# The first three steps of a tokeniser, attention and expert kernel in a sequence of their own

**Profile.** One profiled execution on the slowest core, in us unless ns is written; L12 is line 12 of the kernel. 1 busy time (PEld: TensorE's weight loads), 2 busy tenths in 40 slices (PEclk: granted clock), 3 DMA queues, 4 the chain that ended last, 5 costly groups with the idle time before them and its releaser, 6 DMA issues.

```text
span 578.2 us, 17445 instructions
## 1 busy us (share of the span) xinstructions
PE 480.1 (83%) x4393; PEld 395.6 (68%) x4393; DVE 420.4 (73%) x1588; ACT 348.5 (60%) x910; POOL 382.3 (66%) x766
## 2 busy tenths in 40 slices
PE   5378899999999999999999999999887418777750
PEld 5266678878777888877788887778665307566640
DVE  3556777888888888888888888888785436666650
ACT  1223777777777777777777777777657206554530
POOL 4111556777677777777777777777768415777774
PEclk9578999999999999999999999999899658887875
DMA  3044444455444444443344444334331146555530
GB/s 82 12 113 136 121 146 138 117 165 146 123 121 119 118 122 131 136 125 117 111 124 118 131 130 134 110 107 119 105 89 32 45 129 179 160 147 158 145 91 15
DMA packets 67456, 67.44 MB, mean 117 GB/s; under 512 B 35139, under 2 KB 58447, under 8 KB 67410
## 3 DMA queue, kind: packets, MB, share of 16 engines
q1 hardware_dynamic: 60498, 53.92, 33.5%
q0 software_dynamic: 6336, 12.47, 6.6%
q10 hardware_dynamic: 576, 0.53, 0.3%
HBM read 40.46 MB, written 26.48 MB: 116 GB/s over the span
## 4 chain that ended last, share of the span: by engine, by line
PE 49%; DVE 13%; issue 11%; ACT 8%; DMA 7%; POOL 4%; DVEq 3%; SPq 2%; ACTq 1%; POOLq 0%
PE ps L1021 12%; PE ps L1040 6%; PE ps L1047 3%; PE ps L1078 3%; PE ps L1066 3%; PE ps L1064 3%; DMA out_dram<-y,tile_in 3%; DVE rest L778 3%; ACT P L570 2%; PE ps L1130 2%; DVEq L304 2%; PE ps L1115 2%; PE ps L1150 2%; PE ps L1062 2%; POOL out_dram L555 2%
## 5 line engine op out<-in xcount | busy, mean ns | idle before, releaser
L745 DVE TENSOR_REDUCE nmax<-ps 126x3 f32<-126x378 f32 x256 | 137.0, 545 | 21.4 <-PE ps L1066 20.5
L570 ACT ACTIVATE P<-ps 126x378 f32<-126x378 f32 x256 | 122.8, 483 | 47.9 <-PE ps L1080 46.9
L478 POOL TENSOR_SCALAR_AFFINE_SELECT P<-P 126x252 f32<-126x252 f32 x256 | 102.1, 417 | 66.9 <-ACT P L570 54.0
L555 POOL DMA_INDIRECT out_dram<-y,tile_in x70 | 69.2, 989 | 35.9 <-DVE y L984 19.8
L1021 PE MATMUL ps<-tok_w_sb,xT 128*126 128x128 f32 x640 | 87.3, 288 | 2.2 <-DMA tok_b_sb<-in_L_tok_b_dram 1.8
L1021 PEld LDWEIGHTS ps<-tok_w_sb,xT 128*126 128x126 f32 x640 | 81.8, 203 | 2.9 <-DMA tok_b_sb<-in_L_tok_b_dram 2.2
L528 POOL DMA_INDIRECT bins<-rec,slot x64 | 67.2, 1050 | 21.9 <-issue 13.2
L1078 PE MATMUL ps<-Q,K 99*126 99x252 bf16 x256 | 74.0, 290 | 4.1 <-ACT P L570 2.2
L1066 PE MATMUL ps<-causal,ident_bf 126*126 126x252 bf16 x256 | 70.2, 274 | 0.0
L1064 PE MATMUL ps<-K,Q 96*126 96x252 bf16 x256 | 70.1, 274 | 0.0
L1062 PE MATMUL ps<-K,Q 96*126 96x126 bf16 x256 | 58.8, 230 | 7.5 <-DVE nmax L745 3.8
(11 more groups left out here) (163 smaller groups left out, 1239.1 us busy)
## 6 DMA issues: line engine op xcount, KB each, us to landing
splits<-parts SPq DMA_DIRECT2D x96, 126.0 KB, 2.3
Q<-splits SPq DMA_DIRECT2D x96, 126.0 KB
K<-splits SPq DMA_DIRECT2D x96, 126.0 KB
tile_in<-bins SPq DMA_DIRECT2D x70, 129.0 KB, 2.1
xt<-in_x_dram SPq DMA_DIRECT2D x32, 128.0 KB, 2.8
out_dram<-y,tile_in POOLq DMA_INDIRECT x70, 2.4
experts<-in_L_ffn_W_dram SPq DMA_DIRECT2D x2, 512.0 KB
bins<-rec,slot POOLq DMA_INDIRECT x64, 3.1
```

The source lines that it names most:

```text
L478: g.affine_select(out=diag, in_=diag, compare_op=ALU.is_ge, fill=0.0, base=0, pattern=[[0, 2], [1, HALF]], channel_multiplier=-1).then_inc ...
L555: g.indirect_dma_start(out.rearrange("b t u -> (b t) u"), bass.IndirectOffsetOnAxis(ap=tile_in[:, t.r % RING, IDCOL:REC].bitcast(I32), axi ...
L570: a.activation(P[0:HALF, hd, :], ps[0:HALF, TRN + hd % 2, 0:TRI], ACT.Exp).then_inc(exp_sb, 1)
L745: v.tensor_reduce(nmax[0:HALF, b.r % 2, :, 0, hd], ps[0:HALF, NAT + hd % 2, 0:TRI].rearrange("p (c s) -> p c s", c=3), AX.X, ALU.max, nega ...
```

**Old kernel.**

- median of three runs: 579.33 us
- the profiled execution's own time: 580.0 us
- its span in the profile: 578.2 us
- PE busy (TensorE matmuls): 480.1 us, 83%
- DVE busy (VectorE): 420.4 us, 73%
- POOL busy (GpSimd): 382.3 us, 66%
- ACT busy (ScalarE): 348.5 us, 60%
- share of PE in the chain that ended last: 49%
- granted clock of TensorE, 20 to 32 us: 0.50 of full
- granted clock of TensorE, 80 to 100 us: 1.00

**Reference program.**

```python
# x: 32 sequences of 256 tokens, 128 features; all float32
h = window5(x) @ W_tok + b_tok              # 5 taps: 252 tokens a sequence
n = layernorm(h)                            # no weights
xn = layernorm(n) * gamma + beta
q, k, v = split(xn @ w_qkv)                 # 8 heads of 16
att = softmax(causal(q @ k.T / 4)) @ v
h = h + (att @ w_out + b_out + n)
t = layernorm(h)
p = softmax(t @ Wr + br)                    # 8 experts, the best one is taken
e = argmax(p)
out = h + max(p) * (relu(t @ W1[e] + b1[e]) @ W2[e] + b2[e])
```

**Patch.** Steps 0, 1 and 2 leave the common sequence of each engine for one of their own, in which the works of the new rows come first and the eight score turns of step 2 come last; z of rows 1 and 2 is made in the step of its token statistics. The rows of ones in K are set once, half by VectorE and half by GpSimd, ahead of the first loads' arrival. The folding of the biases is cut in three pieces, which TensorE does between the works of row 1. The addition of the output bias to a row's base moves, in all steps, from the last turn of its step to turn 4 of the next.

```diff
--- before.py
+++ after.py
@@ -187,6 +187,7 @@
         loads, tokeniser_in = sem("loads"), sem("tokeniser_in")
         s_ident, s_fill = sem("s_ident"), sem("s_fill")
         s_const = sem("s_const")
+        s_ones = sem("s_ones")
         s_chain = sem("s_chain")
         s_setup_pe = sem("s_setup_pe")
         s_setup = sem("s_setup")
@@ -282,6 +283,10 @@
 
             return bass.AP(a.tensor, a.offset, [list(a.ap[0]), [T, 2], [1, HALF]])
 
+        def filling(i):
+
+            return isinstance(i.k, int) and i.n < 3
+
         def pipeline(eng, step):
 
 
@@ -467,7 +472,9 @@
             link(g.tensor_copy(token[:], token_i[:]))
             g.tensor_copy(tile_no[:], tile_no_i[:]).then_inc(s_const, 1)
 
+            g.memset(K[ROWS:MROWS, 2:4], 1.0).then_inc(s_ones, 1)
             pool.wait_ge(s_const, 1)
+            pool.wait_ge(s_ones, 2)
 
             def keep_causal(b, hd):
 
@@ -543,8 +550,8 @@
                     if hd == 7:
                         if u.live():
                             norm_factor2(u)
-                        if i.live():
-                            add_bias(i)
+                    if hd == 4 and i.lag(1).live():
+                        add_bias(i.lag(1))
 
             pipeline(pool, step)
 
@@ -654,6 +661,14 @@
 
             def step(i):
                 s, b, u, r = i.lag(3), i.lag(4), i.lag(5), i.lag(6)
+                if filling(i):
+                    xT_copy(i.lag(-1))
+                    if i.n > 0:
+                        second_parts(i.lag(1))
+                        v_copy(i.lag(1))
+                    residual(i)
+                    zT_copy(i)
+                    return qk_copy(i)
                 for hd in range(HEADS):
                     if hd == 2:
                         if u.live():
@@ -712,6 +727,7 @@
             dve.wait_ge(s_fill, 4)
 
             v.memset(V[:, :, :, :, HD:HD + 1], 1.0).then_inc(s_fill, 1)
+            v.memset(K[ROWS:MROWS, 0:2], 1.0).then_inc(s_ones, 1)
 
             dve.wait_ge(loads, 16 * 7)
             for n in range(2):
@@ -725,13 +741,17 @@
             v.tensor_scalar(w_v[:], w_qkv_sb[:, 2 * D:3 * D], gamma_sb[:, 0:1], None, ALU.mult)
             dve.wait_ge(tokeniser_in, 32)
 
-            def fold_biases():
+            def qkv_bias():
                 dve.wait_ge(s_ptail, 1)
                 v.tensor_scalar(qk_bias[:, 0:1], ps[:, 4, 0:1], scale, None, ALU.mult)
                 v.tensor_copy(qk_bias[:, 1:2], ps[:, 4, 1:2])
                 v.tensor_copy(v_bias[:], ps[:, 4, 2:3]).then_inc(s_setup_pe, 1)
+
+            def out_bias_row():
                 dve.wait_ge(s_ptail, 2)
                 v.tensor_tensor(o_bias_row[:], ps[0:1, 5, 0:D], b_out_sb[:], ALU.add).then_inc(s_setup_pe, 1)
+
+            def out_bias():
                 dve.wait_ge(s_ptail, 3)
                 v.tensor_copy(o_bias[:, 0, :], ps[:, 4, 0:D])
                 v.tensor_copy(o_bias[:, 1, :], ps[:, 4, 0:D]).then_inc(s_setup, 1)
@@ -912,16 +932,21 @@
                             stage(b, *rest_of)
 
                 t = i.lag(-1)
+                if filling(i):
+                    if i.n == 0:
+                        turn((normalise, i, 0), (normalise, i, 1))
+                    turn((third_parts, j), (tokens, t), (token_stats, t), (token_moments, t))
+                    if i.n < 2:
+                        turn((normalise, t, 0), (normalise, t, 1))
+                    turn((first_rest, i))
+                    for hd in range(HEADS):
+                        turn((row_max, n, hd))
+                    return turn((second_max, n), (max_part1, n), (max_part2, n))
                 turn((row_max, n, 0), (third_parts, j), (exp_sum, q), (record_gate, q))
                 turn((row_max, n, 1))
                 turn((row_max, n, 2), (positions, q), (own_position, q))
                 turn((slot_sum, q), (row_max, n, 3), (slot_number, q), (normalise, i, 0), (normalise, i, 1))
                 turn((prob_sums, u), (divide, u), (row_max, n, 4))
-                if isinstance(i.k, int) and i.n < 2:
-
-                    v.memset(K[ROWS:MROWS, 2 * i.n:2 * i.n + 2], 1.0).then_inc(s_fill, 1)
-                if isinstance(i.k, int) and i.n == 0:
-                    fold_biases()
                 turn((tokens, t), (row_max, n, 5), (record_id, r), (token_stats, t))
                 turn((token_moments, t), (row_max, n, 6), (logit_bias, r), (logit_max, r))
                 turn((residual, u), (logit_diff, r), (row_max, n, 7), (hits, r), (residual_stats, u), (first_hit, r),
@@ -930,6 +955,9 @@
             tokens(Row(0, 0))
             token_stats(Row(0, 0))
             token_moments(Row(0, 0))
+            qkv_bias()
+            out_bias_row()
+            out_bias()
             pipeline(dve, step)
 
 
@@ -989,16 +1017,21 @@
         @block.tensor
         def _(pe):
             mm, tp = nc.tensor.matmul, nc.tensor.transpose
-            def fold_biases():
+            def fold_qkv_bias():
 
                 pe.wait_ge(loads, 16 * 7)
                 pe.wait_ge(s_setup_pe, 3)
                 pe.wait_ge(s_const, 1)
+                pe.wait_ge(s_ones, 2)
                 mm(ps[:, 4, 0:1], w_raw[:, 0, :], beta_sb[:], start=True, stop=True)
                 mm(ps[:, 4, 1:2], w_raw[:, 1, :], beta_sb[:], start=True, stop=True)
                 mm(ps[:, 4, 2:3], w_qkv_sb[:, 2 * D:3 * D], beta_sb[:], start=True, stop=True).then_inc(s_ptail, 1)
+
+            def fold_out_bias():
                 pe.wait_ge(s_setup_pe, 4)
                 mm(ps[0:1, 5, 0:D], v_bias[:], w_out_sb[:], start=True, stop=True).then_inc(s_ptail, 1)
+
+            def spread_out_bias():
                 pe.wait_ge(s_setup_pe, 5)
                 mm(ps[:, 4, 0:D], ones_row[:], o_bias_row[:], start=True, stop=True).then_inc(s_ptail, 1)
                 pe.wait_ge(s_setup, 1)
@@ -1171,9 +1204,30 @@
             pe.wait_ge(tokeniser_in, 32)
             conv(Row(0, 0), 0)
             conv(Row(0, 0), 1)
+            fold_qkv_bias()
+
+            def fill_step(i):
+
+                j, n, t = i.lag(1), i.lag(2), i.lag(-1)
+                x_transpose(t)
+                if j.live():
+                    project_v(j)
+                if i.n == 0:
+                    fold_out_bias()
+                conv(t, 0)
+                if i.n == 0:
+                    spread_out_bias()
+                conv(t, 1)
+                z_transpose(i)
+                project_qk(i)
+                for hd in range(HEADS):
+                    if n.live():
+                        scores(n, hd)
 
             def step(i):
                 j, n, s, b, u, r, q = i.lag(1), i.lag(2), i.lag(3), i.lag(4), i.lag(5), i.lag(6), i.lag(7)
+                if filling(i):
+                    return fill_step(i)
                 for hd in range(HEADS):
                     if hd == 2 and s.live():
                         max_transpose(s)
@@ -1185,8 +1239,6 @@
                         logits(r)
                     if n.live():
                         scores(n, hd)
-                    if hd == 5 and isinstance(i.k, int) and i.n == 0:
-                        fold_biases()
                     if hd == 1:
                         if u.live():
                             values(u, 1)
```

**After the run.** The kernel now needs 0.71% less time.

The changed kernel takes 575.01 us, the median of 20 runs (569.64 to 581.61), against 578.87 us before (20 runs, 574.54 to 582.17). The ratio is 0.9929, with a 95% interval of 0.9906 to 0.9951: a gain of 0.7%, 3.9 us by the medians and 2.8 to 5.4 by the interval (578.87 x 0.0049 and x 0.0094). The ratio and its interval go by the fast runs alone, the medians by all runs.

The account below looks back on a forecast made before the run. Nothing is full in the first three steps, a chain of small works; then TensorE sets the pace, some 12.7 us a step. About 4 us, perhaps 0.7 and 0.2 sum to 4.9: 574.4 us, between 570.3 and 578.6.

Parts of the forecast that it names:

- Step 0: Start of the kernel: early memset and split folding bring the rest of row 0 at about 21.1, 5.4 us gained.
- my terms: In step 0: row 0's convolution until 10.2, folding 3.5, row 1's transpose and convolution about 3, tokens 0.4; z near 17.
- Steps 1 and 2: From row 0's rest to its last maxima: two steps of about 9.2 us, then eight bunched maxima, ending 45.5 against 49.
- the give-back: In steps 1 and 2, part of the 5.4 us gain is given back, and about 4 us stay.
- A third step shorter by 0.7 us: Behind the bunched maxima: a shorter third step adds perhaps 0.7 us to the gain.
- The bias in turn 4: In the loop, the bias addition moves into Pool's 1.9 us of idle time: 0.2 us gained in all.
- the way to the slower side that I feared: Bunched maxima, half-clock convolutions and stacking waits cost step 0's gain, Pool's bias 0.05 us a step: 581 us; no chance given.
- Its other two parts: On the slower side: half clock through both convolutions, 4.5 us each, and rows that then wait for their stacking DMAs.

**Why the prediction came out right in time and wrong in its parts.**

In this part and the next ones, a row's lead is the time by which ScalarE's copy of the first part of its Q and K comes earlier than in the kernel before, in one traced execution of each kernel.

**What made the kernel faster: the rows of ones in K, set while the loads are awaited.** In the kernel before, VectorE sets them in the first two steps, and the first of the two memsets, 3.42 us with 0.90 us of idle time ahead of it, holds back the folding of the biases and with it the first row. The kernel before with this one part changed took 573.71 us beside 580.43 us (ratio 0.989, 0.984 to 0.994), and each row of its loop comes some 8 us earlier. The changed kernel with the two memsets put back took 580.69 us beside 580.2 us (ratio 1.0036, 0.9997 to 1.0075), and its rows come no earlier than before. So the ones earn all of the gain. The new sequences, as they stand, give a part of it back by the leads (5.8 us at row 8 instead of 8.2 without them); by the times that isn't settled, as the intervals overlap. The Trainium skill, "VectorE: DVE Perf Modes", section "Zero memsets can be issued as uint32 (trn2)", says that a memset's time goes by its elements and not by their size; the trace agrees: with the idle time ahead of them, VectorE's memsets took 4.32 us for 4032 bfloat16 elements a partition on 3 partitions (1.07 ns each) and 2.13 us for 2048 float32 ones on 128 (1.04 ns each).

**Step 0: foreseen, and right in size, in part by luck.** I had the first rest of row 0 (what is left of Q and K when their first bfloat16 part is taken off) at 21.1 us, 5.4 us earlier, from the memset and from the folding between row 1's matmuls. It came at 21.24, 5.24 us earlier. But my terms gave 4.7 us up to the transpose of z and none for the other 0.7. z was transposed 4.06 us earlier (17.64 instead of 21.70), and 1.2 us came behind it, where the products for Q and K ran at a granted clock of 1.00 (0.69 and 0.59 us) and not of 0.50 (1.21 and 1.05 us). And the pieces between the matmuls earn little: with the ones alone moved and the folding in one piece, row 0 led by 5.26 us as well, and by 5.78 with the pieces and the old sequences.

**Missed: the lead of step 0 grows if it is left alone.** I counted with 5.4 us there and with nothing that grows from them. With only the ones moved it is 5.3 us at row 0 and 7.9 at row 8. VectorE began the folding at 14.10 us instead of 18.60, which is 4.50 of the 7.94 us. The small matmuls from there to row 0's Q and K gave 0.76: in both kernels TensorE's granted clock fell from 1.00 to 0.50 of full (1.2 of 2.4 GHz) between 16 and 17 us, and with the ones early the folding was through before it. The clock rose again between 27 and 28 us instead of 33 and 34, and row 2's convolution took 3.95 us instead of 4.47. Row 4's convolution took 2 x 1.26 us instead of 2.31 and 1.26, as the kernel before had the half clock once more from 51 to 54 us: 1.05 us by itself. And 0.56 us came at row 5, where a wait of 0.72 us for a stacking DMA was gone. These pieces are read from the two traces; the clock was in no run changed by itself. (The second memset went away with the first, and the two weren't tried apart; before, it ran from 29.96 to 33.38 us under row 2's convolution, 29.17 to 33.64, and the tokens behind both waited for TensorE, so it held nothing itself.) The Trainium skill, "TensorE: Matmul & The Clock Gate", section "HAM oscillation — how this bites in real kernels", tells of a kernel whose waits throw TensorE back to the slow clock again and again. Here the clock went back and forth too, at 0.50 from 17 to 33 us, from 41 to 44 and from 51 to 54 us in the kernel before and at 1.00 between these stretches; but its first fall came in the same microsecond without the memset, so the memset's wait is not shown to be its cause.

**Steps 1 and 2: the give-back was foreseen, its size mis-sized in both directions.** I had two steps of 9.2 us and the maxima of row 0 done at 45.5 instead of 49, which by my own numbers leaves 3.4 to 3.5 us, and I wrote 4. The row-to-row times were 8.83 and 7.34 us, as row 3's convolution ran at full clock (2.36 us where I took 3.4), and the maxima were done at 43.46. They were bunched as I had said, 4.60 us in one piece, but behind the rest of row 2, for which VectorE sat idle 2.75 us. With that rest put behind the third maximum, the lead at row 3 was 8.55 us instead of 5.89. And where step 2 went in the common order, the first score waited 3.52 us for the DMA that stacks row 0, so what step 1 had won could not be used there either. Of the 11.69 us of lead at row 2 in the changed kernel, 5.89 were left at row 3. Taken together, the three sequences cost 2.36 us: with the common order in their place the lead at row 8 was 8.15 us, not 5.79.

**A third step shorter by 0.7 us: not borne out.** In the changed kernel the lead was 5.57 us at the last part of row 0's maxima (48.86 less 43.29) and 5.89 at row 3, a gain of 0.3, with row 4's first half of the convolution at half clock (2.34 us).

**The bias in turn 4: wrong in sign in the loop, not settled for the whole kernel.** I gave it 0.2 us of gain for its place in GpSimd's idle time in the loop. With this move alone the kernel lost 0.28 us from row 8 to row 30, and the changed kernel's lead fell from 6.27 at row 11 to 5.95 at row 30, while it went from 7.89 to 8.01 where the bias was left in place. Why this happens in jumps of 0.08 to 0.09 us every fourth row stays open. At row 31, the last, the move alone was 0.82 us ahead: TensorE waited 0.52 us for the operand of a transpose instead of 1.21, and its clock stayed at 1.00 where it fell to 0.50 in the kernel before. Against the kernel with the early ones alone, which kept the full clock there, the kernels with the bias moved were 0.35 us faster from row 30 to row 31 (11.59 us instead of 11.94). One run of 583.62 us doesn't say what is left of this at the end.

**The sum.** I forecast 4.9 us of gain; the medians lie 3.9 us apart, and the interval of the ratio spans 2.8 to 5.4 us. In the way to the slower side that I feared, the bunched maxima are real, but the three sequences together took 2.4 us of 8 and left the kernel faster. Its other two parts didn't come: the convolutions in steps 1 and 2 took 3.39 and 2.36 us and not 4.5, and in its first 60 us TensorE waited for no stacking DMA in the changed kernel. That the total came within 1 us is in part luck: the lead in the loop was larger than my sum, the third step gave 0.3 us where I had 0.7, and the bias lost where I had it win. The lead was about 6 us in the loop and 7.23 at row 31 in the one execution of the changed kernel that was traced. What stands between that and 3.9 us isn't settled; behind row 30 the traced executions of these kernels took between 176.6 and 182.1 us for nearly the same instructions, with TensorE's granted clock between 0.50 and 1.00 there, so the end of the kernel scatters by more than the difference in question.

**What to carry to other kernels.**

In the first steps of a pipeline, look for setup work that stands in an engine's order between a row's works, and move it to where that engine waits for the first loads anyway; try it alone before the order of anything else is touched. A lead that one stage gains is worth what the next scarce thing leaves of it: read the same milestone in each row of both traces, and where the lead falls, look for the order or the DMA that took it at that row. When works are bunched, put no work with an operand that is still to come ahead of them.

**What the runs showed of the hardware that was not expected.**

From the timelines of the kernel before:

```profile
1.41 1.76 DVE L709 MEMSET V<- 128x2048 f32 x1 [0.37 <-issue]
...
3.18 0.27 DVE L710 MEMSET blank<- 128x257 f32 x1
...
8.19 0.44 DVE L718 COPY w_raw<-w_qkv_sb 128x128 f32<-128x128 f32 x2 [4.49 <-DMA b_r_sb<-in_L_ffn_br_dram]
```

On VectorE, the memset of 3 partitions took as long per element as those of 128. Its row says 3.42 us for 4032 elements, 0.85 ns each, and the row of 2048 elements 0.86 ns each. But 0.90 and 0.37 us of idle time stand ahead of these two, mostly with nothing awaited that the profile shows, and ahead of the memset of 257 elements, 0.27 us or 1.05 ns each, there is none. Counted with it they take 1.07 and 1.04 ns, so the idle time looks like a part of the memset that its row leaves out; the 0.90 us came with the memset of K wherever that stood. GpSimd needed 3.45 us for the other half, with no such idle time.

The two memsets of K ran at the same time (4.60 to 8.02 and 5.65 to 9.10 us), and VectorE's took no longer than alone. But the copies that VectorE began behind its own memset, while GpSimd's was still running, took 0.98 to 1.05 us in all five kernels with the early memsets and ended at 9.26 or 9.27, wherever they had begun; in the three others they took 0.44 to 0.45 us. It cost nothing here, as the tokens of row 0 came at 10.23 us instead of 10.26. That GpSimd's memset held them is the likely reading, but no run parts the two.

Taking away two memsets, one of which had held row 0 back by 4.5 us, gave a further 2.7 us of lead in the rows up to the eighth (5.26 to 7.94), 1.05 of them by the clock in one convolution.
